# K and V of the cross-attention made in the tail of the first stage, and two pairs of spectrum banks for the convolution

**Profile.** The page is one execution under the profiler, slowest core; times in us unless marked ns, Lnnn a source line. Parts: engine busy times, 40 slices in busy tenths (PEclk is TensorE's granted clock), DMA queues, the critical chain, the costliest instruction groups (busy, mean ns, idle before and its releaser), DMA issues.

```text
span 711.9 us, 11157 instructions
## 1 busy us (share of the span) xinstructions
PE 536.0 (75%) x3380; PEld 394.7 (55%) x3380; DVE 401.4 (56%) x1277; ACT 286.0 (40%) x669; POOL 197.3 (28%) x189
## 2 busy tenths in 40 slices
PE   3599867744428998068995899898985699999980
PEld 1276564634317887025773557676763366666650
DVE  5457878795643433336824838758346355555545
ACT  2738582725204654023222064361612155554540
POOL 1112404434253555153222000122141223323230
PEclk9859999866558999579997689998866799999995
DMA  8810001200022322792000000000030311111106
GB/s 262 251 40 1 1 0 57 57 0 31 15 75 61 84 83 65 240 381 100 1 1 0 1 1 1 8 25 20 12 113 7 74 35 46 38 45 42 42 27 177
DMA packets 45039, 44.88 MB, mean 63 GB/s; under 512 B 8141, under 2 KB 40031, under 8 KB 44255
## 3 DMA queue, kind: packets, MB, share of 16 engines
q1 hardware_dynamic: 34903, 31.14, 14.7%
q0 software_dynamic: 4544, 9.35, 4.1%
q10 hardware_dynamic: 5536, 3.68, 1.8%
HBM read 31.77 MB, written 12.38 MB: 62 GB/s over the span
## 4 chain that ended last, share of the span: by engine, by line
PE 40%; DVE 9%; ACT 3%; DMA 3%; POOL 2%; issue 2%; SPq 0%; POOLq 0%; DVEq 0%; ACTq 0%
PE psum L1911 5%; PE psum L1925 5%; PE psum L1912 5%; PE psum L1724 3%; PE psum L1918 2%; PE psum L1661 2%; PE psum L1628 2%; PE psum L1693 2%; DVE conv_idft L2125 2%; PE psum L1734 2%; PE psum L1618 1%; PE psum L1763 1%; DVE x L2398 1%; PE psum L1667 1%; PE psum L1751 1%
## 5 line engine op out<-in xcount | busy, mean ns | idle before, releaser
L2438 POOL DMA_INDIRECT slot_rows<-xat_xn_all,xat_slot_i x32 | 30.8, 961 | 137.4 <-DVE xat_slot_i L2195 128.8
L2444 POOL DMA_INDIRECT outputs<-xat_xn,xat_kT x39 | 37.3, 958 | 97.3 <-DVE xat_xn L2388 97.3
L1995 ACT ACTIVATE arena<-psum 128x512 f32<-128x512 f32 x64 | 32.9, 611 | 63.5 <-PE psum L1724 63.2
L1294 POOL DMA_INDIRECT outputs<-first_o,arena x39 | 37.3, 957 | 38.1 <-DVE first_o L1227 38.1
L2377 DVE TENSOR_SCALAR arena<-psum 128x512 f32<-128x512 f32 x39 | 27.0, 692 | 29.8 <-PE psum L1911 29.8
L2087 ACT ACTIVATE arena<-arena 128x512 f32<-128x512 f32 x39 | 24.6, 631 | 45.3 <-DVE arena L2377 45.3
L2382 DVE TENSOR_TENSOR arena<-arena,psum 128x512 f32<-128x512 f32 x39 | 26.9, 688 | 27.2 <-ACT arena L2087 27.2
L2125 DVE TENSOR_REDUCE conv_idft<-psum 128x4 f32<-128x1024 f32 x32 | 37.4, 1210 | 8.2 <-PE psum L1693 7.9
L1925 PE MATMUL psum<-ffn_down,arena 128*128 x312 | 41.4, 276 | 0.6 <-DVE xat_xn L2388 0.6
L1911 PE MATMUL psum<-ffn_up,xat_qT 128*128 x78 | 40.9, 607 | 0.0
L1912 PE MATMUL psum<-ffn_up,xat_qT 128*128 x78 | 40.4, 600 | 0.0
(11 more groups left out here) (390 smaller groups left out, 1367.1 us busy)
## 6 DMA issues: line engine op xcount, KB each, us to landing
ffn_up<-in_ffn_up SPq DMA_DIRECT2D x1, 4096.0 KB, 15.1
arena<-slot_rows SPq DMA_DIRECT2D x39, 64.5 KB, 1.8
xat_kT<-slot_rows SPq DMA_DIRECT2D x39, 64.5 KB, 1.8
dep_ctx<-in_ctx SPq DMA_DIRECT2D x1, 2048.0 KB, 8.7
arena<-outputs SPq DMA_DIRECT2D x8, 256.0 KB, 6.8
arena<-outputs ACTq DMA_DIRECT2D x8, 256.0 KB, 5.1
ffn_down<-in_ffn_down SPq DMA_DIRECT2D x1, 2048.0 KB, 18.8
arena<-in_blank SPq DMA_DIRECT2D x2, 967.5 KB, 4.6
```

Source lines behind the costliest of these rows:

```text
L1294: pool.indirect_dma_start(out=outputs_d, out_offset=bass.IndirectOffsetOnAxis(ap=row[:, n % ROW_LANES, D:D + 1].bitcast(U32), axis=0), in_ ...
L1995: act.activation(prob[:, s, hd, :, :], bank[RING[n % 4]].rearrange("p (a t) -> p a t", a=2), ACT.Exp, scale=XD ** -0.5).then_inc(probs_rea ...
L2438: pool.indirect_dma_start(out=rows_d, out_offset=bass.IndirectOffsetOnAxis(ap=slot_i[:, k, t:t + 1], axis=0), in_=xn_all[:, k, t, :], in_o ...
L2444: pool.indirect_dma_start(out=outputs_d, out_offset=bass.IndirectOffsetOnAxis(ap=row[:, n % ROW_LANES, D:D + 1].bitcast(U32), axis=0), in_ ...
```

**Timings so far.**

| what | before |
|---|---|
| device time, median of 3 | 712.04 us (706.07 to 712.64) |
| the profiled execution: its time, its span | 713.85 us, 711.9 us |
| TensorE matmul busy | 536.0 us (75%) |
| VectorE busy | 401.4 us (56%) |
| ScalarE busy | 286.0 us (40%) |
| GpSimd busy | 197.3 us (28%) |
| mean granted TensorE clock | 0.847 |

**Task.**

```python
# layer 0
x = x + retention(layernorm(x))
x = x + depool(layernorm(x), ctx)
x = x + moe(layernorm(x))          # 8 experts, 2 per token, width 176
# layer 1
u = layernorm(x) @ Win.T + b_in
x = x + fft_convolution(u, kernel) @ Wout.T + b_out   # FFT of 512 points, kernel from A, B, C, dt
k, v = split(ctx @ W_src.T + b_src)                   # 8 heads of 16; needs ctx alone
q = layernorm(x) @ W_tgt.T + b_tgt
x = x + cross_attention(q, k, v, mask)
x = x + moe(layernorm(x)) + shared_expert(x)          # 8 experts, 2 per token, width 512
```

**Modification.** K and V get buffers that last over both stages. In the first stage these bytes first hold the context (in K) and the patch ends and kernel gains (in V). The transposed context is loaded to the bytes of retention's scores, the weights to those of the rotary table, the mask to four partitions. These matmuls and their copies out of PSUM are placed among the last steps of routing, on banks that are free there; ScalarE makes the copies of pairs 0 and 1 and of K of pair 2, VectorE the others. GpSimd sets V to ones and makes the mask there. The second stage loses all of this, and its first loads go out at the end of the first stage. The convolution alternates between banks 2, 3 and 6, 7 for the spectrum, TensorE's order runs two pairs ahead, and VectorE's order is moved with it.

```diff
+        self.kT = self.sb(ctx, "kT", [P, PAIRS, 2, WIDE])
+        self.v = self.sb(ctx, "v", [P, PAIRS, PAIR, XH, HEAD_ROWS])
...
-            "ctx": self.preload_early("dep", "ctx", [P, NT, DC], arg["ctx"].rearrange("(t p) d -> p t d", p=P)),
+            "ctx": self.kT[:, :, :, :].rearrange("p i g t -> p (i g t)").rearrange("p (t d) -> p t d", t=NT),
+        self.loads["dep"].append((self.dep["ctx"], arg["ctx"].rearrange("(t p) d -> p t d", p=P)))
...
-        end_at = sb("end_at", [P, B, S])
+        shared = core.v[:, :, :, :, :].rearrange("p i j h n -> p (i j h n)")
+        end_at = shared[:, 0:B * S].rearrange("p (b s) -> p b s", b=B)
-        gains = sb("gains", [P, HALF, STRIP])
+        gains = shared[:, B * S:B * S + HALF * STRIP].rearrange("p (a c) -> p a c", c=STRIP)
...
+        wk = rope[:, 0:2, :]
+        wv = rope[:, 2, :].rearrange("p (a n) -> p a n", a=2)
+        kmask_b = rope[0:PAIRS, 3, :].bitcast(BF16)
+        mask_rows = wqk[0:PAIRS, :, :].rearrange("p a n -> p (a n)")
+        pick_rows = wvg[0:PAIRS, :]
+        pick_b = upto_s[0:PAIRS, :].bitcast(BF16)
+        ctxT = [core.arena[:, part(i, 2 * WIDE)].rearrange("p (a t) -> p a t", a=2) for i in range(PAIRS)]
...
+        K_BANK, V_BANK = ((4, 3), (0, 4), (4, 0), (0, 4)), (4, 0, 4, 0)
...
             sp.dma_start(blank, core.arg["blank"].bitcast(F32).rearrange("p (n c) -> p n c", c=ROW)).then_inc(blank_loaded, 16)
+            sp.wait_ge(vg_ready, PAIR * PAIRS)
+            sp.dma_start(wk, core.arg["xat_wk"].rearrange("(a p) n -> p a n", p=P)).then_inc(kv_loaded, 16)
+            sp.dma_start(wv, core.arg["xat_wv"].rearrange("(a p) n -> p a n", p=P)).then_inc(kv_loaded, 16)
+            sp.dma_start(mask_rows, core.arg["mask"].rearrange("o (q t) -> (o q) t", q=PAIRS)).then_inc(kv_loaded, 16)
+            sp.dma_start(pick_rows, core.arg["xat_pick"]).then_inc(kv_loaded, 16)
             sp.wait_ge(blank_loaded, 16)
             sp.dma_start(rows_d[E * REGION:SLOTS, :].rearrange("(n p) c -> p n c", p=P),
                          blank[:, E:BLANK, :]).then_inc(blanks_placed, 16)
+            sp.wait_ge(o_scaled, 2 * PAIRS)
+            for i in range(PAIRS):
+                sp.dma_start(ctxT[i], core.arg["ctxT"].rearrange("(a p) t -> p a t", p=P)[:, :, part(i, WIDE)]
+                             ).then_inc(ctx_loaded[i], 16)
             place_blanks(sp, range(E // 2))
             sp.wait_ge(blanks_placed, 16 * (E + 1))
...
-            load_first_outputs(sp, 0, (0,))
+            load_first_outputs(sp, 0, range(PAIRS))
...
+            def make_k(i, g):
+                if (i, g) == (0, 0):
+                    pe.wait_ge(kv_loaded, 4 * 16)
+                    pe.wait_ge(mask_set, 2)
+                    pe.wait_ge(y_added, PAIRS)
+                elif (i, g) == (0, 1):
+                    pe.wait_ge(ranks_read, last - 1)
+                elif (i, g) == (1, 0):
+                    pe.wait_ge(dep_added, PAIRS)
+                elif g == 0:
+                    pe.wait_ge(k_copied, 2 * i)
+                else:
+                    pe.wait_ge(v_copied, i)
+                if g == 0:
+                    pe.wait_ge(ctx_loaded[i], 16)
+                at = bank[K_BANK[i][g]]
+                for a in range(2):
+                    pe.matmul(at, wk[:, a, part(g)], ctxT[i][:, a, :], start=(a == 0), stop=False)
+                pe.matmul(at, pick_b[:, part(i)], kmask_b, start=False, stop=True).then_inc(k_ready, 1)
+            def make_v(i):
+                pe.wait_ge(k_copied, 2 * i + 1)
+                for j in range(PAIR):
+                    for a in range(2):
+                        mm = pe.matmul(bank[V_BANK[i]][:, part(j)], ctxT[i][:, a, part(j)], wv[:, a, :], start=(a == 0), stop=(a == 1))
+                mm.then_inc(v_ready, 1)
...
             make_kernel(last, 2)
+            make_k(0, 0)
+            make_k(0, 1)
             make_dep_patches(last)
             turn_routed(last - 1)
             turn_dep(last)
             pe.wait_ge(kern_kept, last)
             route(last - 1, 7)
+            make_v(0)
             make_dep(last)
+            pe.wait_ge(k_copied, 2)
             rank(last - 1)
             core.wait_loaded(pe, "conv")
             pe.wait_ge(kern_kept, PAIRS)
             pe.wait_ge(ages_ready, 4 * PAIRS)
             transpose_tiles(pe, bank[1], lambda j: kern[:, j, :], ident[:, :]).then_inc(kern_turned, 1)
+            make_k(1, 0)
+            make_k(1, 1)
             turn_routed(last)
             pe.wait_ge(logits_kept, last)
             route(last, 7)
+            make_v(1)
             rank(last)
+            make_k(2, 0)
+            make_k(2, 1)
             spectrum.tensor(pe, 2)
+            make_v(2)
+            make_k(3, 0)
+            make_k(3, 1)
+            make_v(3)
+            pe.wait_ge(k_copied, 2 * PAIRS)
+            pe.wait_ge(v_copied, PAIRS)
             pe.wait_ge(tables_ready, 1)
             pe.wait_ge(spectrum.kspec_copied, 6)
             columns = [pe.alloc_register(f"first_column{c}") for c in range(2 * LANES)]
...
+            def copy_k(i, g):
+                act.wait_ge(k_ready, 2 * i + g + 1)
+                act.activation(core.kT[:, i, g, :], bank[K_BANK[i][g]], ACT.Identity, bias=core.conv["kbias"][:, g:g + 1]
+                               ).then_inc(k_copied, 1)
+            def copy_v(i):
+                act.wait_ge(v_set, i // 2 + 1)
+                act.wait_ge(v_ready, i + 1)
+                act.activation(core.v[:, i, :, :, 0:XD], bank[V_BANK[i]].rearrange("p (j h n) -> p j h n", j=PAIR, h=XH),
+                               ACT.Copy).then_inc(v_copied, 1)
...
                     normalise_routed(i - 1)
+            core.wait_loaded(act, "conv")
+            act.wait_ge(u_gained, PAIRS)
+            copy_k(0, 0)
+            copy_k(0, 1)
             copy_routed(last - 1)
             keep_kernel(last, 2)
             normalise_dep(last)
             keep_logits(last - 1, 7)
             copy_dxT(last)
+            copy_v(0)
+            copy_k(1, 0)
             normalise_routed(last)
+            copy_k(1, 1)
             copy_routed(last)
             keep_logits(last, 7)
+            copy_v(1)
+            copy_k(2, 0)
+            copy_k(2, 1)
             act.wait_ge(gaps_ready, 1)
             act.activation(soft[:, :, :], soft[:, :, :], ACT.Exp).then_inc(soft_ready, 1)
             act.preload_act_table(ACT.Silu)
...
             spectrum.copy_spectrum(vec, 2)
+            copy_v(2)
+            copy_k(3, 0)
+            copy_k(3, 1)
+            copy_v(3)
             def step(n):
                 s = n % 2
...
                     pool.wait_ge(rows_named, 1)
+                if i == last:
+                    pool.wait_ge(kv_loaded, 4 * 16)
+                    pool.wait_ge(set_up, 4)
+                    pool.tensor_copy(pick_b, pick_rows).then_inc(mask_set, 1)
+                    pool.tensor_scalar(kmask_b, mask_rows, 0.0, MASKED, ALU.is_equal, ALU.mult).then_inc(mask_set, 1)
                 if i:
                     add_bias(i - 1)
                 gate_o(i)
@@ -1284,6 +1398,9 @@
                     gain_u(i)
                 if i >= 2:
                     scatter(i - 2)
+            for half, (done, n) in enumerate(((ends_ready, PAIRS), (kern_ready, PAIRS))):
+                pool.wait_ge(done, n)
+                pool.memset(shared[:, part(half, B * S)], 1.0).then_inc(v_set, 1)
             add_bias(last)
             scatter(last - 1)
             scatter(last)
...
+        SPECTRUM = (2, 6)
...
         def _(sp):
-            def load_ctx(i):
-                sp.dma_start(ctxT[i], core.arg["ctxT"].rearrange("(a p) t -> p a t", p=P)[:, :, part(i, WIDE)]
-                             ).then_inc(ctx_loaded[i], 16)
-            core.load(sp, "kv")
-            load_ctx(0)
-            sp.dma_start(mask_row[:, :], core.arg["xat_pick"]).then_inc(mask_loaded, 16)
+            core.load(sp, "xat")
             core.load(sp, "qmask")
-            for i in range(1, PAIRS):
-                core.load_outputs(sp, 0, i)
-                load_ctx(i)
-            core.load(sp, "xat")
             sp.dma_start(gather[:, :, :], core.arg["gather"].rearrange("p (c n) -> p c n", c=8)).then_inc(consts_loaded, 16)
             sp.dma_start(spread[:, :, :], core.arg["spread"].rearrange("p (c n) -> p c n", c=8)).then_inc(consts_loaded, 16)
             core.load(sp, "ffn1")
...
-                        mm = pe.matmul(bank[2 + m // 2][:, part(m % 2, S)].rearrange("p (s d) -> p s d", s=2),
+                        mm = pe.matmul(bank[SPECTRUM[i % 2] + m // 2][:, part(m % 2, S)].rearrange("p (s d) -> p s d", s=2),
...
-            make_k(0, 0)
-            make_k(0, 1)
-            make_v(0)
-            make_k(1, 0)
-            make_k(1, 1)
-            turn_conv(0)
-            make_u(0)
-            make_v(1)
-            transform(0)
+            for i in range(2):
+                turn_conv(i)
+                make_u(i)
+                transform(i)
```

(132 more changed lines are left out.)

5 lines of the change are left out of this document (removed).

**Outcome.** The edit saved 2.9% of the run time.

| | before | after |
|---|---|---|
| device time, median | 712.09 us (706.07 to 712.64, 4 runs) | 690.19 us (686.76 to 692.04, 4 runs) |
| ratio | 1 | 0.9706, 95% interval 0.9664 to 0.9747 |
| span of the profiled execution | 711.9 us | 684.9 us |
| first weighted sum of the second stage starts | 291.4 us | 295.5 us |
| first transpose of the convolution | 322.25 us | 303.71 us |

The time fell by 21.9 us, 2.9%. The profiled execution after the change is the fastest of its four, so its span is 27.0 us shorter, more than the medians differ. Medians are taken over all executions, while a ratio leaves out slow ones, which took over 1.5% longer than the fastest of the same kernel.

What follows compares the result with a forecast made beforehand. The prediction took the mask and then TensorE to bound the second stage's start, and VectorE to limit the convolution after the change. Its terms were 712 - 33 + 4, about 683 us, range 671 to 695.

Steps and rivals of the forecast that it cites:

- TensorE stood idle at the start of the second stage behind the mask: Start of the second stage: no matmul before GpSimd's mask row (7.10 us), TensorE idle 24.83 us until first K at 308.53 us.
- the convolution would gain 33 us: Second stage's convolution: score maxima start at about 359 us instead of 394.31, 35 us sooner, less 2 us for slower transforms.
- The step that failed: Convolution: VectorE becomes the limit, beginning at about 291.4 us with 51.3 us of work, ending at about 343 us.
- some 10 us to the maxima and 6 us of waiting: Convolution: about 10 us from VectorE's work to first score maxima, some 6 us VectorE waits while the first pair's pipeline fills.
- For transforms at the lower clock 2 us were taken off: Convolution: TensorE is less busy, so transforms run at the lower clock, taking 2 us off the 35 us gain.
- 4 us would be lost in the first stage: Routing's tail: late first K, V of pair 0 before the last depooling product and ScalarE's ordered copies delay the scatter 4 us.
- The strongest way to a slower kernel: Routing's tail: low-clock K (30 us) and V (about 10 us) all delay the scatter, convolution gains 33: 719 us; slower 0.03.

**Why the prediction was right, and the step of it that was too large.**

Main cause: K, V and the mask left the start of the second stage. The convolution's first transpose came 8.2 us after the first weighted sum of that stage instead of 30.8 us, 22.6 us sooner, of the 24.4 us by which the whole convolution shrank (102.9 to 78.5 us, from that sum to the first row maxima of the attention scores). With K, V and the mask moved and the convolution left in its old order with one pair of banks, it took 77.4 us, and the time fell by 2.5% (ratio 0.9752, 0.9685 to 0.9819). When only the mask row of the kernel before was made earlier, the transpose came 9.3 us sooner, the convolution shrank by 8.8 us and the time fell by 1.5% (ratio 0.9855, 0.9814 to 0.9896); the other 13.3 us are K and V that stood ahead of the transpose.

The range of the prediction, 671 to 695 us around 683 us, holds the measured 690.19 us. The gain was 21.9 us where it said 29 us: 24.4 us in the convolution less 4.1 us by which the second stage starts later are 20.3 us of it. The range was wide enough for a convolution that gained 9 us less than forecast.

1. That TensorE stood idle at the start of the second stage behind the mask was right: 24.83 us of idle time before the first K, and 9.3 us of gain when the mask alone was made earlier.

2. That the convolution would gain 33 us was too much by 9 us; it gained 24.4 us. The step that failed took VectorE as the limit from then on, with 51 us of work, some 10 us to the maxima and 6 us of waiting. VectorE's work was sized well: 54.92 us over the whole convolution before, 54.15 us after. But it was idle for 24.3 us, where a convolution shorter by 33 us would have left it about 16 us, because TensorE and VectorE waited on each other in turn. The new order on VectorE puts the moments of pair 2 (mean and variance for its norm) ahead of the copy of u of pair 1 (the product with Win, which the transform reads). TensorE waited 8.00 us for that copy, and the next transform then took 6.77 us instead of 3.72 us, while VectorE waited 3.79 us for it in turn. With this copy (and that of pair 2) moved one place earlier, the wait was 0.96 us, the transform 3.72 us and the convolution 72.4 us, with VectorE's busy time the same (53.81 us). In a second pair of profiles, on one chip, the convolution went from 76.6 to 72.5 us, and the ratio to the kernel before from 0.9678 to 0.9591. So this copy's place costs 4.0 to 6.1 us, the larger part of what the convolution took beyond the 69.9 us that were forecast for it (8.6 us in the first profile, 6.7 us in the second). About half of the 8.00 us points to GpSimd: the moments of pair 2 took 7.0 us beside its work, those of pair 3 took 3.1 us without it. Whether another place for GpSimd's work would do as well as moving the copy was not tried.

3. For transforms at the lower clock 2 us were taken off; they cost more. Of the four transforms at 3.7 us each, two took 6.76 and 6.77 us at a granted clock of 0.54 (nearly all of it at the lower of the clock's two levels) and one 5.41 us at 0.68, 7.8 us together above the 3.72 us at 1.00; 3 us of this is the transform of the step above. In a second profile of the changed kernel it was 5.8 us, and the convolution 2.0 us shorter. The granted clock of the convolution fell from 0.85 to 0.78, with less matmul work and longer gaps. The Trainium skill, in "TensorE: Matmul & The Clock Gate", section "Part 1: The HAM clock gate", says that TensorE runs at 1.2 or 2.4 GHz by how busy it has been. By that, the trace agrees: 6.77 us followed an idle time of 8.00 us, and 3.72 us one of 0.96 us. The last idle time alone does not tell it: a transform took 5.41 us behind one of 2.27 us in the changed kernel, and 3.72 us behind one of 2.28 us with the copy moved.

4. Taking K and V out between the steps of later pairs gave little. From the first transpose to the first maxima the kernel took 72.1 us before and 70.3 us after the change, although TensorE was relieved of the remaining K and V. With one pair of spectrum banks and the old order of the convolution, and K and V still in the first stage, the convolution took 77.4 us against 78.5 and 76.6 us in two profiles of the changed kernel. So the second half of the change brought the convolution nothing measurable as it was ordered: it removed a wait of 6.85 us near the end and added the one of 8.00 us.

5. That 4 us would be lost in the first stage was right in its size, since the second stage starts 4.1 us later, and at 293.0 to 296.4 us in five profiles with this first stage, against 291.4 and 289.8 us in two with K and V in the second. Its reason was not borne out: the routing's tail took 92.6 us against 92.0 us, with 25.6 us more of matmuls in it, because they fill gaps and run while rows are scattered. The rest lies ahead of the first scatter (1.1 us) and in the expert loop (2.4 us) in the two executions compared; but the first scatter alone differs by 4.6 us among the five profiles (123.9 to 128.5 us), so these shares are not shown. Without the matmuls and copies of K and V the tail took 90.6 us, and the second stage still started 2.0 us later than in the kernel before. What takes these 2 to 4 us stays open; that the size came out right is in part luck.

6. The strongest way to a slower kernel, in which all of K and V at the low clock delays the scatter, did not come about. It had 3.75 us for each half of K and about 10 us for V, the latter from no row shown; in the tail the eight halves took 1.88 to 2.79 us each, and the four of V 11.5 us. With K and V in it TensorE's granted clock in the tail rose from 0.65 to 0.78, and without their matmuls and copies it was 0.65 again.

Behind the convolution, where nothing was changed, the profiled executions differ by more than the changes above: the stretch from the first maxima to the last scatter to the experts took 163.0 us at a granted clock of 0.83 before, and 156.5 us at 0.88 and 165.9 us at 0.81 in two executions of the changed kernel; with the old convolution restored it was 165.9 us as well. So the 27.0 us between the two profiled spans are not all the change's, and whole times were compared by medians.

**What to carry to other kernels.**

Work that needs only inputs goes where an engine waits for others, above all if it now stands ahead of the first step of a stage: look for what the first matmul of a stage waits for, and for what is done before the step that the rest depends on. Here this took 22.6 us from the start of a stage, while the stage ahead of it ended about 4 us later. When one engine is relieved, read the order of the next one for the small copy that the relieved engine waits for, and put it ahead of work that is needed later. A second pair of buffers gave nothing measurable here until that order let the engine run ahead; a busy time of 54 us in a stretch of 78 us is not yet a limit.

**What the runs showed of the hardware.**

GpSimd's mask operation on one partition was slow: 7.10 us for 1x2048 from float32 to bf16 (is_equal, then multiply), and 7.11 us in the run that made the mask early, while VectorE did nothing. The same operation on four partitions of 512 elements took 1.94 us in the changed kernel, and a float32 multiply and add on 128x2048 elements 2.05 us. Whether the bf16 output or the comparison makes it slow was not tried.

VectorE was slowed while GpSimd worked on SBUF. Eight weighted sums of 128x128 took 5.83 us beside that mask operation, and 2.31 us in the run without it there. In the changed kernel three operations on 128x4 elements took 1.23, 1.88 and 1.13 us beside GpSimd's work, where their like take 0.16 us. Each of the three ended 0.01 to 0.03 us after a GpSimd instruction did (at 320.76, 322.80 and 324.03 us). The Trainium skill, "SBUF — State Buffer", section "Who interferes with whom", says that a VectorE instruction with two SBUF inputs contends with a GpSimd instruction that reads SBUF. By that, the trace agrees for the weighted sums, which read two tensors in SBUF.
